# Row maxima read in pairs of PSUM banks, with a rearranged pipeline for the per-row scales

## The edit

The row maxima are made in pairs: two matmuls of one head and query tile go to two neighbouring banks, and one VectorE instruction reads both and gives two partial maxima. Pieces of 400 columns are widened to 401 (one column is read twice), so that both halves have one width. The ring gives a pair the places (0, 1) or (2, 3), and a single tile one bank, always the place that was taken longest ago.

The row pipeline changes with it. The inverse deviation comes from a logarithm and an exponential on ScalarE, with one Newton step on GpSimd, in place of a square root on ScalarE and a reciprocal on VectorE. The clip is done on the bf16 integers in one instruction a batch, where it was eight instructions of fp32 rows a batch in the two roundings together. The high part of a query tile is written by ScalarE and the low part in one VectorE instruction, with the scale folded into `swq`. The transposes of the next batch's rows move from the first step of group 3 to steps 7 to 11 of group 2, some steps of the row work shift, and the value tiles of group 0 stand last in their step.

```diff
+PAIRS = PIECES // 2
+PAIR_WIDTH = [max(PIECE[2 * h:2 * h + 2]) for h in range(PAIRS)]
+PAIR_AT = [[PIECE_AT[2 * h], PIECE_AT[2 * h + 1] + PIECE[2 * h + 1] - PAIR_WIDTH[h]] for h in range(PAIRS)]
...
-V_AT = {6: 1, 7: 2, 8: 4, 9: 5, 10: 7, 11: 8, 12: 10}
+V_AT = {6: 1, 7: 2, 8: 4, 9: 5, 10: 8, 11: 10, 12: 11}
 CTX_AT = [2, 2, 3, 4, 5, 6, 7, 8, 9, 10, 11, 12, 12]
-X_STATS, X_STD, X_RSTD, X_NORM, X_AMAX, X_SCALE = (1, 2), 3, 4, (5, 6), {6: (0, 1), 7: (2,), 8: (3,)}, 8
-X_ROUND, X_CLIP, X_INT = (9, 10), (10, 11), (11, 12)
-O_SCALE, O_ROUND, O_CLIP, O_INT, O_TURN, Y_AT = 3, (4, 5), (5, 6), (7, 8), 9, 10
-H_STD, H_RSTD, H_NORM, LATE_HEADS = 1, 2, (3, 4), 10
+X_STATS, X_STD, X_RSTD, X_NORM, X_AMAX, X_SCALE = (1, 2), 3, 6, (6, 7), {7: (0, 1), 8: (2, 3)}, 8
+X_ROUND, X_INT, X_CLIP = (9, 10), (10, 11), 12
+O_SCALE, O_ROUND, O_INT, O_CLIP, O_TURN, Y_AT = 4, (4, 5), (6, 7), 8, 9, 10
+H_STD, H_NORM, LATE_HEADS = 0, (3, 4), KT - 1
 HALF_TILES = (range(TT // 2), range(TT // 2, TT))
 FIRST_X, NEXT_X = 0, 6
+TURN_X = (7, 8, 9, 10, 11)
...
-    return [("max", b, g, j, qt, i) for j in range(GH) for qt in range(TT) for i in range(PIECES)]
+    return [("max", b, g, j, qt, i) for j in range(GH) for qt in range(TT) for i in range(PAIRS)]
+
+
+def left_chunks(i):
+    return range(2 * i // 3, 2 * (i + 1) // 3)
...
-    return (x_tiles(nb) if ng == 0 else []) + [("q", nb, ng)]
+    return [("q", nb, ng)]
...
-        tiles += [("v", b, t) for t in V_AT if V_AT[t] == kt]
         tiles += head_tiles(b - 1, GROUPS - 1) if kt == 2 else []
         tiles += [("oiT", b - 1, c) for c in range(DC)] if kt == O_TURN else []
         tiles += [("y", b - 1, t) for t in range(TT) if min(Y_AT + t, KT - 1) == kt]
+        tiles += [("v", b, t) for t in V_AT if V_AT[t] == kt]
...
         tiles += [("ctxT", b + 1, t) for t in range(KT) if CTX_AT[t] == kt]
+        tiles += [key for key, at in zip(x_tiles(b + 1), TURN_X) if at == kt]
...
-        uses, held, at = [0] * NBANKS, [None] * NBANKS, 0
-        for key in order:
-            k = at % NBANKS
-            at += 1
-            uses[k] += 1
-            self.banks[key], self.count[key] = [k], uses[k]
-            self.before[key] = [held[k]] if held[k] else []
-            held[k] = (k, uses[k])
+        uses, held, taken = [0] * NBANKS, [None] * NBANKS, [-1] * NBANKS
+        for at, key in enumerate(order):
+            width = 2 if key[0] == "max" else 1
+            places = [list(range(k, k + width)) for k in range(0, NBANKS, width)]
+            banks = min(places, key=lambda ks: sorted((taken[k] for k in ks), reverse=True))
+            last = banks[-1]
+            uses[last] += 1
+            self.banks[key], self.count[key] = banks, uses[last]
+            self.before[key] = [held[k] for k in banks]
+            for k in banks:
+                held[k], taken[k] = (last, uses[last]), at
...
-            def open_tile(*key):
-
-                for k, count in ring.before[key]:
+            def open_tile(*key, part=0):
+
+                if ring.before[key][part]:
+                    k, count = ring.before[key][part]
                     pe.wait_ge(bank_free[k], count)
-                return r_ps[ring.bank(*key)]
+                return r_ps[ring.banks[key][part]]
...
-                    at, w = PIECE_AT[i], PIECE[i]
-                    ps = open_tile(*key)
-                    last = nc.tensor.matmul(ps[:, 0:w], q_stack[0:KSPLIT, g % 2, j, qt * P:(qt + 1) * P],
-                                            k_stack[0:KSPLIT, g % 2, j, at:at + w], start=True, stop=True)
+                    w = PAIR_WIDTH[i]
+                    for part, at in enumerate(PAIR_AT[i]):
+                        ps = open_tile(*key, part=part)
+                        last = nc.tensor.matmul(ps[:, 0:w], q_stack[0:KSPLIT, g % 2, j, qt * P:(qt + 1) * P],
+                                                k_stack[0:KSPLIT, g % 2, j, at:at + w], start=True, stop=True)
...
-            def deviations(ready, count, done):
+            def deviations(n, ready, count, done):
 
                 act.wait_ge(ready, count)
-                nc.scalar.activation(std[:, :], mv[:, :, 1], ACT.Sqrt, bias=eps[:, :]).then_inc(done, 1)
+                nc.scalar.activation(log_var[:, :], mv[:, :, 1], ACT.Ln, bias=eps[:, :]).then_inc(var_logged, 1)
+                act.wait_ge(var_logged, n)
+                nc.scalar.activation(root[:, :], log_var[:, :], ACT.Exp, scale=-0.5).then_inc(done, 1)
...
+                elif kind == "q":
+                    g = key[2]
+                    wait_read(act, *key)
+                    nc.scalar.activation(q_hi[:, :], qf[:, :], ACT.Identity, bias=bq_col[:, g:g + 1]).then_inc(q_hi_ready, 1)
...
                 dve.wait_ge(done, n)
-                step.mark(V.reciprocal(rstd[:, :], std[:, :]))
+                step.mark(V.scalar_tensor_tensor(out=newton[:, :], in0=mv[:, :, 1], scalar=EPS, in1=root[:, :],
+                                                 op0=ALU.add, op1=ALU.mult))
+                step.settle()
+                step.mark(V.scalar_tensor_tensor(out=newton[:, :], in0=newton[:, :], scalar=-0.5, in1=root[:, :],
+                                                 op0=ALU.mult, op1=ALU.mult))
+                step.settle()
+                step.mark(V.scalar_tensor_tensor(out=rstd[:, :], in0=newton[:, :], scalar=1.5, in1=root[:, :],
+                                                 op0=ALU.add, op1=ALU.mult))
                 step.settle()
                 V.scalar_tensor_tensor(out=shift[:, :], in0=mv[:, :, 0], scalar=-1.0, in1=rstd[:, :],
                                        op0=ALU.mult, op1=ALU.mult).then_inc(ready, 1)
 
-            def clip_rows(src, tiles, ready, count, done):
-
-                for t in tiles:
-                    dve.wait_ge(ready, count + t + 1)
-                    V.tensor_scalar(src[:, t, :], src[:, t, :], ROUND + 127.0, ROUND - 127.0, ALU.min, ALU.max).then_inc(done, 1)
+            def clip_integers(ready, b, done):
+
+                dve.wait_ge(ready, (b + 1) * TT)
+                V.tensor_scalar(q_int[:, :, :], q_int[:, :, :], 127.0, -127.0, ALU.min, ALU.max).then_inc(done, 1)
...
                     V.scalar_tensor_tensor(out=qf[:, :], in0=ps[:, :], scalar=swq[:, g:g + 1], in1=sx_row[:, :],
                                            op0=ALU.mult, op1=ALU.mult).then_inc(free_of(*key), 1)
-                    wait_read(dve, *key)
-                    step.mark(V.tensor_scalar(qf[:, :], qf[:, :], SCALE, bq_col[:, g:g + 1], ALU.mult, ALU.add))
-                    step.settle()
-                    step.mark(V.tensor_copy(q_hi[:, :], qf[:, :]))
-                    step.settle()
-                    V.tensor_tensor(q_lo[:, :], qf[:, :], q_hi[:, :], ALU.subtract).then_inc(q_split, 1)
+                    dve.wait_ge(q_hi_ready, group(b, g) + 1)
+                    V.scalar_tensor_tensor(out=q_lo[:, :], in0=qf[:, :], scalar=bq_col[:, g:g + 1], in1=q_hi[:, :],
...
                     g, j, qt, i = key[2:]
-                    ps = full(dve, *key)
-                    V.reduce_max(piece_max[:, j * TT + qt, i:i + 1], ps[:, 0:PIECE[i]], X_AXIS
+                    full(dve, *key)
+                    V.reduce_max(piece_max[:, j * TT + qt, 2 * i:2 * i + 2], both_banks(key)[:, :, 0:PAIR_WIDTH[i]], X_AXIS
                                  ).then_inc(free_of(*key), 1)
-                    if (j, qt, i) == (GH - 1, TT - 1, PIECES - 1):
+                    if (j, qt, i) == (GH - 1, TT - 1, PAIRS - 1):
...
-                for key in early_tiles(b, g, kt) + lead_tiles(b, g, kt) + fill_tiles(b, g, kt):
+                fill = fill_tiles(b, g, kt)
+                last = [key for key in fill if key[0] == "v"] if g == 0 and kt > 2 else []
+                for key in early_tiles(b, g, kt) + lead_tiles(b, g, kt) + fill[:len(fill) - len(last)]:
                     tile(key)
+                if g in (1, 2) and b + 1 < B:
+                    x_part(b + 1, next_x(g, kt))
                 if kt == 0 and s:
                     divide_heads(s // KT - 1)
-                if g in (1, 2) and b + 1 < B:
-                    x_part(b + 1, next_x(g, kt))
                 if g == 0 and b:
                     o_part(b - 1, kt)
-                if g == 1 and b:
-                    h_part(b - 1, kt)
+                for key in last:
+                    tile(key)
                 if (b, g) == (B - 1, GROUPS - 1) and kt in SPLIT_STEPS:
                     for i in range(2):
                         split_weights(*divmod((kt - SPLIT_STEPS[0]) * 2 + i, DC))
...
+            def inverse_std(n, root_ready, rstd_ready):
+
+                pool.wait_ge(root_ready, n)
+                step.settle()
+                step.carry_wait()
+                step.mark(G.tensor_scalar(newton[:, :], mv[:, :, 1], EPS, None, ALU.add))
+                for k in range(2):
+                    step.settle()
+                    step.carry_wait()
```

(100 more changed lines are left out.)

## What the kernel has to compute

```python
x = x + jnp.tanh(g_xattn[0]) * _L0_xattn_ref(_layernorm(x, axis=-1), ctx_2048, ...)
x = x + jnp.tanh(g_ffn[0]) * _L0_ffn_ref(_layernorm(x, axis=-1), ...)   # 32 experts, 4 of them a token

def _qdq(x):
    s = jnp.maximum(jnp.max(jnp.abs(x), axis=-1, keepdims=True) / 127.0, 1e-08)
    return jnp.clip(jnp.round(x / s), -127.0, 127.0) * s

def _L0_xattn_ref(x, cond, wq, bq, wkv, bkv, wp, bp):
    q = _qdq(x) @ _qdq(wq).T + bq                  # x: (8, 512, 512), cond: (8, 1601, 512)
    k, v = jnp.split(cond @ wkv.T + bkv, 2, axis=-1)
    attn = jax.nn.softmax(jnp.einsum('bnhd,bmhd->bhnm', q, k) * scale, axis=-1)   # 16 heads of 32
    o = jnp.einsum('bhnm,bmhd->bnhd', attn, v).reshape(B, N, C)
    return _qdq(o) @ _qdq(wp).T + bp
```

## The kernel as it stood

| what | value |
|---|---|
| time, median of 3 (lowest to highest) | 2839.47 us (2839.05 to 2843.74) |
| the profiled execution's own time, and its span | 2842.47 us, 2840.5 us |
| granted TensorE clock, mean | 0.98 |
| busy share: TensorE, VectorE, GpSimd, ScalarE | 91%, 71%, 67%, 48% |
| busy from 1000 to 1280 us: TensorE, VectorE, GpSimd, ScalarE | 264.1, 216.8, 204.1, 160.4 us |
| the copy of a group's heads out of PSUM (one a group, 32) | starts from 179.0 to 2254.8 us |
| head products of one step (L997, eight matmuls in one run) | 1.06 us |
| span by the chain that ended last | TensorE 53%, VectorE 19%, no wait shown 10%, GpSimd 7% |
| total TensorE idle before the maxima's matmuls, ended by a maximum read (L1447) | 191.1 us, 459 times |

### Profiler output for the unedited kernel

One profiled execution on the slowest core, in us unless ns is written; L12 is line 12 of the kernel. 1 busy time (PEld: TensorE's weight loads), 2 busy tenths in 40 slices (PEclk: granted clock), 3 DMA queues, 4 the chain that ended last, 5 costly groups with the idle time before them and its releaser, 6 DMA issues.

```text
span 2840.5 us, 43888 instructions
## 1 busy us (share of the span) xinstructions
PE 2588.1 (91%) x14924; PEld 1093.7 (39%) x14924; DVE 2018.3 (71%) x3990; ACT 1376.8 (48%) x2468; POOL 1894.7 (67%) x1616
## 2 busy tenths in 40 slices
PE   6798999999989999999999999999999789987987
PEld 4333433333333333333333333334333234443766
DVE  5678678867886787778768877787778777772222
ACT  4156456655564566446645764575455531110111
POOL 1187777777777766867786868677768724434556
PEclk8999999999999999999999999999999899998999
DMA  4121112211221122102220321031111314326994
GB/s 144 34 55 50 33 39 79 59 24 39 79 59 24 38 79 61 41 20 85 60 51 9 101 56 39 21 97 45 39 53 24 119 62 152 121 98 199 314 260 73
DMA packets 146479, 215.63 MB, mean 76 GB/s; under 512 B 24857, under 2 KB 78105, under 8 KB 146257
## 3 DMA queue, kind: packets, MB, share of 16 engines
q1 hardware_dynamic: 130352, 195.92, 23.1%
q0 software_dynamic: 15904, 16.91, 3.3%
HBM read 126.49 MB, written 34.24 MB: 57 GB/s over the span
## 4 chain that ended last, share of the span: by engine, by line
PE 53%; DVE 19%; issue 10%; POOL 7%; DMA 6%; ACT 4%; SPq 1%; POOLq 0%; DVEq 0%; ACTq 0%
DVE piece_max L1447 9%; PE r_all L855 9%; PE o_ps L997 9%; PE r_all L884 8%; PE s_ps L981 8%; POOL prob_acc L1780 6%; PE r_all L894 6%; DMA out_rows<-probs,slot_init 4%; PE r_all L965 2%; PE sum_ps L1010 2%; ACT probs L1223 2%; PE r_all L1083 1%; PE r_all L944 1%; PE sum_ps L1018 1%; PE r_all L873 1%
## 5 line engine op out<-in xcount | busy, mean ns | idle before, releaser
L1780 POOL TENSOR_TENSOR prob_acc<-prob_acc,probs 128x512 f32<-128x512 f32 x1196 | 1501.4, 1290 | 219.2 <-ACT probs L1223 218.1
L1223 ACT ACTIVATE probs<-s_ps 128x512 f32<-128x512 f32 (+1 forms) x1664 | 935.4, 596 | 677.8 <-PE s_ps L981 619.1
L1447 DVE TENSOR_REDUCE piece_max<-r_all 128x1 f32<-128x400 f32 (+1 forms) x2048 | 1026.2, 566 | 84.2 <-PE r_all L894 79.3
L894 PE MATMUL r_all<-k_flat,q_stack 96*128 96x400 f16 (+1 forms) x2048 | 582.1, 338 | 92.3 <-DVE piece_max L1447 30.9
L981 PE MATMUL s_ps<-q_stack,k_flat 97*128 97x512 f16 (+1 forms) x1664 | 610.2, 386 | 15.1 <-ACT probs L1223 12.3
L997 PE MATMUL o_ps<-probs,v_sb 128*32 128x512 f32 (+1 forms) x3328 | 447.1, 609 | 2.3 <-ACT probs L1223 1.9
L981 PEld LDWEIGHTS s_ps<-q_stack,k_flat 97*128 97x128 f16 (+1 forms) x1664 | 159.1, 99 | 537.6 <-ACT probs L1223 365.6
L1777 POOL COPY prob_acc<-probs 128x512 f32<-128x512 f32 x128 | 72.9, 612 | 412.7 <-ACT probs L1223 407.4
L894 PEld LDWEIGHTS r_all<-k_flat,q_stack 96*128 96x128 f16 x2048 | 199.9, 98 | 370.8 <-DVE piece_max L1447 160.2
L1809 POOL DMA_INDIRECT slot_rows<-payload,slot x128 | 128.5, 1004 | 171.1 <-DVE slot L1672 108.0
L1441 DVE SCALAR_TENSOR_TENSOR k_pair<-r_all,bk_col,k_pair 128x400 f16<-128x400 f32 (+1 forms) x128 | 80.8, 633 | 150.2 <-ACT k_pair L1178 149.8
(11 more groups left out here) (267 smaller groups left out, 2970.3 us busy)
## 6 DMA issues: line engine op xcount, KB each, us to landing
k_flat<-k_pair SPq DMA_DIRECT2D x384, 100.1 KB, 2.2
ctx_raw<-in_ctx SPq DMA_DIRECT2D x96, 256.0 KB, 3.0
xin<-in_x SPq DMA_DIRECT2D x16, 1024.0 KB, 5.8
q_stack<-q_hi SPq DMA_DIRECT2D x256, 32.0 KB, 1.9
x_rows<-xin SPq DMA_DIRECT2D x8, 1024.0 KB, 4.8
h_rows<-work SPq DMA_DIRECT2D x8, 1024.0 KB, 5.0
v_sb<-x_rows SPq DMA_DIRECT2D x8, 1024.0 KB, 6.0
out_rows<-v_sb SPq DMA_DIRECT2D x8, 1024.0 KB, 5.3
```

The lines of the kernel that those rows point to most:

```text
L894: last = nc.tensor.matmul(ps[:, 0:w], q_stack[0:KSPLIT, g % 2, j, qt * P:(qt + 1) * P], k_stack[0:KSPLIT, g % 2, j, at:at + w], start=True ...
L1223: nc.scalar.activation(probs[0:w, slot, j, :], s_ps[j % SBANKS][0:w, :], ACT.Exp).then_inc(probs_ready, 1)
L1447: V.reduce_max(piece_max[:, j * TT + qt, i:i + 1], ps[:, 0:PIECE[i]], X_AXIS).then_inc(free_of(*key), 1)
L1780: last = G.tensor_tensor(prob_acc[:, j, :], prob_acc[:, j, :], probs[:, slot, j, :], ALU.add)
```

## Expected

VectorE was taken to bound steps with maxima, TensorE those with values, GpSimd close behind. Of VectorE's savings 60 us show, less 25 for pair waits and 5 for GpSimd, plus 25 for loads and queries: 55 us, so 2785 us (2738 to 2822).

## Measured

New time over old: 1.0073, so slower.

The changed kernel took 2860.36 us (median of 4 runs, 2859.07 to 2868.99) against 2841.38 us for the kernel before: ratio 1.0073, 95% interval 1.0051 to 1.0096. The prediction had 2785 us with a range up to 2822 us.

The account below looks back on a forecast made before the run.

Parts of the forecast that it names:

- The rest of the change: Row pipeline: queries 43 us and clips about 30 us less VectorE; table loads and query chain show 25 us; GpSimd takes 5.
- Which engine bounds the kernel: Attention stretch: VectorE holds steps making row maxima, TensorE those making values, with GpSimd close behind both.
- The saving of the paired read: Row maxima: a pair pays the fixed part, some 0.09 us, once; 1,024 pairs save about 90 us of VectorE.
- share for the path: VectorE sets the pace in about half of the steps, so about 60 of its 163 us could show.
- The wait for a whole pair: Two pair places replace four single ones; TensorE waits, scores and head products queue behind: 25 us taken off.
- The clips: Row pipeline: eight clips of about 0.71 us a batch become two on narrow integers, about 30 us less.
- The table loads: ScalarE square roots no longer swap tables: four loads of 1.28 us a batch, 36 us in seven batches.
- The other side: Pair holds half the ring through head products, VectorE runs dry: 100 us against 80 us gains, about 2860 us; slower 0.09.

## Afterwards

### Why the prediction was wrong

The main cause of the measured time is that the pairs cost 79.6 us more than they gave: with the maxima single again and everything else of the change kept, the kernel took 2780.8 us, against 2860.4 us with the pairs and 2841 to 2843 us before the change. The rest of the change gained 62 us. The 79.6 us were taken apart by runs that changed one thing at a time:

| from, to | us | what it prices |
|---|---|---|
| single maxima 2780.8, the same in the pairs' order of tiles 2811.8 | +31.0 | three or four pairs a step, in two-matmul units |
| to pair places, still two reads 2882.2 | +70.5 | two places of two banks, handed over and freed as a whole |
| to one read of both banks 2860.4 | -21.9 | the shorter reading of 1,024 pairs |

So where the prediction summed 33 us for the paired read, 25 us off for the wait and 47 us net for the rest to a gain of 55 us, the runs give 21.9 - 70.5 - 31.0 + 62 = -18 us.

**Which engine bounds the kernel: in part right.** The prediction said that VectorE holds the steps with maxima and TensorE those with values. Before the change and with single maxima VectorE reads over 20 maxima in a row without a gap. With pairs it stops after every two to four of them. In the changed kernel VectorE worked 136 us less than before and still waited 218 us for maxima, where it had waited 84 us. The prediction had put the saved work at 163 us.

**The saving of the paired read: near right back to back, too high in the kernel and on the path.** It was put at 0.09 us a pair, 90 us in all. Back to back, four pairs took 3.69 us, or 0.92 us each, and two single reads took 1.01 us in a run of seven and 0.99 us in a run of 21, which is 0.07 to 0.09 us a pair. Over the whole kernel VectorE's time with the maxima fell from 1026.2 to 962.3 us, so 64 us and not 90. The prediction's share for the path was 60 us for 163 us of VectorE work, which is 33 us for the pairs. Put in place of two reads at the same hand-over, the paired read gave 21.9 us.

**The wait for a whole pair: the step that failed.** Two pair places in place of four single ones would make TensorE wait for a whole pair, and this was taken off at 25 us. The pair places cost 70.5 us, nearly three times that, and with the order of tiles that comes with them 101.5 us. Both sides of the hand-over count. With each bank freed after its own read the two-read kernel took 2842.0 us instead of 2882.2 us, and with each bank signalled after its own matmul 2858.9 us. The first is TensorE's side: in steps 4 and 6 of group 3 the value tile, which needs one bank, started 1.12 us after the last pair ahead of it, with the next scores queued behind it. With single maxima this was 0.17 us, with single banks in the pairs' order 0.53 us, with two reads of a pair 1.18 us, and with these freed one by one 0.70 us. The second is VectorE's side: the first pair after the head products comes late, and VectorE stands still for 0.3 to 0.6 us between runs of two to four pairs.

The traces show where in a batch the three parts lie. This is the time between the first exponentials of successive groups, averaged over the second to the seventh batch, as differences between the runs of the table above:

| us a batch | group 0 | group 1 | group 2 | group 3 |
|---|---|---|---|---|
| pairs' order of tiles | +1.2 | +0.2 | +1.7 | +0.8 |
| pair places | +2.9 | +1.6 | +2.0 | +2.9 |
| one read in place of two | -0.6 | -1.3 | -0.7 | -0.4 |
| together | +3.5 | +0.5 | +3.0 | +3.3 |

Group 1 has almost no other tiles between its maxima, and there the one read gives back most of what the pair places cost. Groups 0, 2 and 3 mix pairs with value, context and row tiles, and there it does not. Freeing by halves gave most in these three groups (1.8, 1.7 and 1.3 us against 1.0 us in group 1), and filling by halves gave most in group 1 (1.4 us). The prediction priced the wait of scores and head products behind a pair; it had no term for a tile of one bank that finds both pair places taken.

**How the tiles fall on the steps: not in the prediction at all.** A step's tiles are dealt over four turns, one behind each head's scores. Seven maxima and a value tile are eight tiles, two a turn. Four pairs and a value tile are five, so the last turn has a pair and right behind it the value tile. The pairs' order by itself, with single banks, cost 31 us. Steps 4 and 6 of group 3 took 5.8 us with single maxima, 6.1 to 6.2 us in the pairs' order, and 6.9 us in the changed kernel. But these steps also carry eight pieces in place of seven, and their neighbours six: steps 3 to 7 together took 29.0 us, 29.1 us and 31.1 us. So beside the value tiles the pair places cost and the order hardly does. The order costs most in group 2, beside the context and row tiles; by what wait was not run apart and stays open.

**The rest of the change: under-sized.** Without the pairs' own terms the prediction had 47 us: 25 us for table loads and the query chain, 27 us as the share of the shorter VectorE work in clips and queries, less 5 us for GpSimd. Measured were 62 us beside single maxima and 76 us beside pairs. The clips are two instructions a batch now, 16 in all, and went from 41.4 to 20.5 us of VectorE, 21 us less where 30 us were expected. The table loads went from 34 to 5, 37 us off ScalarE. The Trainium skill, "ScalarE: Activation LUTs", section "What ACT_TABLE_LOAD costs", gives about 1283 ns for the load itself, and the rows of this kernel agree at 1283 ns. How the 62 us divide among loads, clips, queries and the moved tiles was not run apart and stays open.

**The other side.** The case named against the forecast, VectorE dry after the head products because a pair holds half of the ring, with 2860 us, had the time right and the mechanism in part. It set 100 us against 80 us of gains, and the runs show 101.5 us against 84 us. That the sum fits is partly luck: filling late, which is the wait it named, is 23 us of it, freeing late is 40 us and the order 31 us. The forecast gave 0.86 to a faster kernel because its price for the ring was too low.

### What to carry to other kernels

A wider read of a small ring saves the fixed part of an instruction (0.06 to 0.09 us a pair here) but turns four places into two, and both engines then wait for the other's whole unit. Before fusing reads, count the places that are left and look in the timeline for the longest run of other work on the producer; the consumer must have that much in stock. If a fused unit is wanted, deal it over the steps again by time, and do not let a tile that needs one bank stand right behind two of them. When two changes come together, run each alone: here one was worth 62 us and the other took 80 us back.

### What was not expected of the hardware

The reading time itself followed the columns: 0.566 us for 400 columns and 0.985 us for two times 400 or 401, so 0.419 us for 401 more. In the same trace VectorE's tensor-tensor instructions that read one bank took 425 ns for 256 columns and 692 ns for 512, which is 1.04 ns a column and would make 418 ns of 401. Reading into the neighbouring bank in the same instruction therefore shows no price of its own.

Some VectorE operations became slower in the new row pipeline without being changed. This is the line that adds the attention output to the rows, from the answer for its line in the kernel after; the columns are minimum, median and maximum ns:

```profile
L1489 DVE TENSOR_TENSOR xin<-xin,work x32: 691/693/1499, 444.6 to 2329.2; 128x512 f32<-128x512 f32 x32
```

Before, the same instruction took 691 to 695 ns every time. With single maxima it is slow as well (mean 968 ns, here 1031 ns), and with the pairs alone it is not (693 ns). In the kernel after, 14 of the 32 are slow, and the timeline shows what stands beside them, first in the kernel after, then at the same place in the kernel before:

```profile
720.90 2.49 POOL L1815 TENSOR_TENSOR prob_acc<-prob_acc,probs 128x512 f32<-128x512 f32 x2 [0.26 <-ACT probs L1252]
722.44 1.50 DVE L1489 TENSOR_TENSOR xin<-xin,work 128x512 f32<-128x512 f32 x1
```

```profile
714.61 0.69 DVE L1461 TENSOR_TENSOR xin<-xin,work 128x512 f32<-128x512 f32 x1
714.70 2.95 POOL L1780 TENSOR_TENSOR prob_acc<-prob_acc,probs 128x512 f32<-128x512 f32 x2 [1.66 <-ACT probs L1223]
```

Both engines add two tiles of SBUF here. In all 14 slow cases GpSimd's addition was running when VectorE's began, and VectorE's ended 0.55 us after it. With 0.95 us of GpSimd's addition left it took 1.50 us. With single maxima there are 14 slow ones too, which took 1.59 us with 1.04 us left and 1.06 us with 0.51 us left. Before the change the two met seven times, and GpSimd's addition began 0.10 us after VectorE's: VectorE kept its 0.69 us, and that addition took 1.73 us where most take 1.27 us. So in these traces the addition that begins second is held up by the first, and the new row pipeline made that VectorE's. It costs VectorE 32 x 0.34 = 11 us. The four in the experts' stretch ran beside another GpSimd instruction and kept 692 ns.
